# Holding the weight transfers until the first quarter of x is in

### What is the reference?

```python
def reference(x, W_K, W_Q, W_V, W_O, W1, b1, W2, b2):   # x: (4, 1024, 128) f32, 16 heads of 64
    xn = layernorm(x)
    k, q, v = (einsum('ihd,bpd->biph', W, xn) for W in (W_K, W_Q, W_V))
    scores = einsum('biph,biqh->biqp', k, q)                  # causal mask, then
    attn = softmax(masked(scores) / sqrt(64), axis=-1)
    z = einsum('biph,biqp->biqh', v, attn)
    s = einsum('df,bqf->bqd', W_O, flat(z))
    g = silu(relu(xn @ W1 + b1) @ W2 + b2)                    # 128 -> 512 -> 128
    return x + s * g
```

### What does the change do?

One wait is put into SyncE's program, behind its two issues of x and ahead of all other issues: it goes on when all of the first quarter, `x[0]`, has landed. Nothing else differs.

```diff
             for n in (0, 2):
                 sp.dma_start(x_nat[:, n * EACH:(n + 1) * EACH, :], x[n]).then_inc(x_in[n], 16)
+            sp.wait_ge(x_in[0], 16)
             sp.dma_start(w_raw[:, 0, FIRST], wqkv[0][:, FIRST]).then_inc(first_in, 16)
             sp.dma_start(w1_raw, w1).then_inc(w1_in, 16)
             sp.dma_start(w_raw[:, 0, OTHERS], wqkv[0][:, OTHERS]).then_inc(w_in[0], 16)
```

### What did one profiled run look like?

How to read it: one execution, slowest core, us unless ns; L and a number is a source line. 1 busy time by engine, 2 the same in 40 slices (tenths; PEclk the granted TensorE clock), 3 DMA queues, 4 the chain that set the end, 5 groups by cost and what they waited for, 6 DMA issues and landing times.

```text
span 152.3 us, 3275 instructions; the slowest of 8 cores (151.2 to 152.3 us)
## 1 busy us (share of the span) xinstructions
PE 145.6 (96%) x1180; PEld 103.9 (68%) x1180; DVE 107.0 (70%) x287; ACT 99.2 (65%) x191; POOL 89.7 (59%) x87
## 2 busy tenths in 40 slices
PE   6699999999999999999999999999999999999991
PEld 4486887478558648856888585878676575975580
DVE  1765988368999999857885929597775549832564
ACT  3389964997668537858977798947686636941010
POOL 7258000006828896058712699998999699699230
PEclk9999999999999999999999999999999999999998
DMA  4898000000000000000100011010001100212202
GB/s 103 209 292 319 16 4 2 2 18 0 4 6 13 4 0 15 4 0 17 58 17 11 0 28 60 21 55 19 5 0 44 49 1 1 72 22 70 72 0 69
DMA packets 6523, 6.49 MB, mean 43 GB/s; under 512 B 3020, under 2 KB 4588, under 8 KB 6508
## 3 DMA queue, kind: packets, MB, share of 16 engines
q1 hardware_dynamic: 6220, 6.03, 13.7%
q10 hardware_dynamic: 288, 0.26, 0.6%
HBM read 5.41 MB, written 0.29 MB: 37 GB/s over the span
## 4 chain that ended last, share of the span: by engine, by line
PE 89%; ACT 4%; DMA 2%; DVE 2%; issue 1%; DVEq 0%
PE z_ps L642 20%; PE pair L618 19%; PE pair L601 9%; PE pair L628 6%; PE pair L497 5%; PE pair L506 4%; PE pair L502 4%; PE pair L664 4%; PE pair L566 3%; PE pair L652 3%; PE pair L567 3%; PE pair L568 2%; DMA tokens<-x 2%; PE pair L642 2%; ACT less_max L703 1%; PE pair L682 1%
## 5 line engine op out<-in xcount | busy, mean ns | idle before, releaser
L474 POOL TENSOR_TENSOR acc<-acc,prob 128x768 f32<-128x768 f32 (+5 forms) x44 | 52.7, 1199 | 11.8 <-DVE prob L930 7.4
L784 ACT ACTIVATE prob<-pair 128x896 f32<-128x896 f32 (+4 forms) x48 | 36.9, 814 | 11.6 <-PE pair L628 10.6
L642 PE MATMUL z_ps<-prob,vals 128*64 128x256 f32 (+7 forms) x240 | 32.1, 405 | 0.0
L912 DVE TENSOR_REDUCE part_max<-pair 128x2 f32<-128x1024 f32 x16 | 19.4, 1220 | 9.6 <-PE pair L601 9.4
L642 PEld LDWEIGHTS z_ps<-prob,vals 128*64 128x64 f32 x240 | 15.4, 136 | 14.6 <-issue 9.5
L905 DVE CUSTOM_DVE_ANT_0 pair<-pair,consts_sb,part_max 128x256 f32<-128x256 f32 (+1 forms) x32 | 18.3, 623 | 9.1 <-PE pair L601 8.1
L703 ACT ACTIVATE less_max<-turned 4x128 fp32r<-4x128 f32 x64 | 19.6, 307 | 5.9 <-DVE turned L985 5.1
L467 POOL COPY acc<-prob 128x128 f32<-128x128 f32 x8 | 2.3, 289 | 34.9 <-DVE prob L930 33.5
L618 PE MATMUL pair<-q_hi,k_hi 64*128 64x448 f32 (+7 forms) x128 | 21.0, 313 | 0.3 <-ACT gate L770 0.2
L618 PE MATMUL pair<-q_hi,k_lo 64*128 64x448 f32 (+7 forms) x128 | 20.9, 311 | 0.0
L618 PE MATMUL pair<-q_lo,k_hi 64*128 64x448 f32 (+7 forms) x128 | 20.9, 310 | 0.0
(11 more groups left out here) (103 smaller groups left out, 252.4 us busy)
## 6 DMA issues: line engine op xcount, KB each, us to landing
tokens<-recip_rows SPq DMA_DIRECT2D x14, 128.0 KB, 2.9
early<-wqkv SPq DMA_DIRECT2D x3, 384.0 KB, 8.7
wo_sb<-wo SPq DMA_DIRECT2D x1, 512.0 KB, 8.9
less_max<-less_max SPq DMA_DIRECT2D x8, 51.0 KB
tokens<-x ACTq DMA_DIRECT2D x2, 128.0 KB, 4.1
tokens<-x SPq DMA_DIRECT2D x2, 128.0 KB, 3.7
early<-w SPq DMA_DIRECT2D x1, 256.0 KB, 6.4
early<-wqkv SPq DMA_DIRECT2D x1, 256.0 KB, 6.6
```

The lines of the kernel that those rows point to most:

```text
L474: nc.gpsimd.tensor_tensor(a[:, :, q0:OWN], a[:, :, q0:OWN], prob[:, slot % RING, :, col:col + queries_of(j)], ALU.add)\
L642: last = mm(bank[lo_half(h), q0 % bank_queries(p):q0 % bank_queries(p) + q1 - q0], vals[(p // 2) % 2][:, j, (p % 2) * P + h * DH:(p % 2) * ...
L784: nc.scalar.activation(prob[:, slot % RING, :, 0:width], pair_of(e)[:, :, 0:width], ACT.Exp)\
L912: last = nc.vector.tensor_reduce(out=part_max[p % 2][:, :, t], in_=banks[:, :, 0:width], axis=AX_X, op=ALU.max)
```

### What were the times without the change?

| | |
|---|---|
| time, median of 3 runs | 154.98 us (154.06 to 174.41) |
| time of the profiled execution | 154.32 us, span of its slowest core 152.3 us |
| PE, share of the span busy | 96% (145.6 us) |
| DVE / ACT / POOL | 70% / 65% / 59% |
| moved from 0 to 22 us | 3.59 MB of 6.49 MB |
| granted TensorE clock | 0.995 to 1.000 on all cores |

### Did it help?

Slower: a run takes 0.51% more time than it did.

| | before | after |
|---|---|---|
| time, median of 22 runs each | 155.25 us (lowest 154.06) | 155.68 us (lowest 154.89) |
| time, median of the runs that the ratio takes | 154.75 us (14 runs) | 155.65 us (20 runs) |
| ratio | | 1.0051, 95% interval 1.0028 to 1.0075 |
| span of the profiled execution, slowest core | 152.3 us | 153.8 us |
| spans, median of the two dies | 151.6, 151.7 us | 153.1, 152.5 us |

The held weights make the kernel slower by 0.5%, about 0.8 us.

The account below looks back on a forecast made before the run. Transfers bound the start, and TensorE, without a break from about 10 us, keeps any delay. 154.6 us before + 1.5 us for chunk 1 - 0.1 us = 156.0 us, range 154.6 to 157.7 us.

Parts of the forecast that it names:

- What bounds the start: Kernel start: transfers set the pace, DMA engines 96% busy between 9 and 11 us; TensorE keeps any hold-up to the end.
- Which transfer matters: Early weight transfers: first weights, w1 and rest of chunk 0 have over 1 us of slack each; chunk 1 has none.
- How much later the weights land: SyncE's queue: issues move by 2.8 us, landings by less, since weights stood behind x; 1.9 us taken for every weight.
- What of it reaches TensorE: Chunk 1's rounding, eviction and split: 1.9 - 0.1 = 1.8 us later, less some 0.3 us other work: about 1.5 us.
- The sum: Whole kernel: 154.6 us before, plus 1.5 us for late chunk 1, minus 0.1 us, giving 156.0 us.
- What x gains: Loading of x at the start: x0 leads its own queue, so it gains at most 0.2 us.
- Contention with the weights: Start: without weights x's quarters land 0.8 us sooner, landings slip only 0.9 us; time 153.8 us, no separate chance given.

### Why was the prediction right in direction and too large in size?

**The main cause.** The changed kernel is slower by 0.51% (interval 0.28 to 0.75) because the second chunk of the Q, K and V weights, "chunk 1", lands later, and TensorE has to stand for it. With no wait in the queue and chunk 1 put behind two other transfers the kernel took 1.5% more (0.9% on the cores that kept their clock) and showed the same waits; with chunk 1 alone issued ahead of the wait, its first product on TensorE came 0.9 of the lost 1.2 us sooner; with the wait put where the transfer queue still held work, chunk 1 was in time and no loss was seen (first product 14.34 us against 14.27 us; ratio 0.996, 0.986 to 1.006).

**What bounds the start: right.** The prediction said that TensorE has no slack behind 10 us and keeps what it loses there. In every kernel whose cores kept their clock in this stretch, the first exponential of the first pair of heads came 16.2 us behind the first product of chunk 1.

**Which transfer matters: right.** It said that the first weights, w1 and the rest of chunk 0 have slack and chunk 1 has none. Before, chunk 1 landed 0.0 to 0.5 us (mean 0.2 us) ahead of its rounding. After the change ScalarE waited up to 1.6 us for chunk 1; with the first weights 1.3 us late and chunk 1 early, the first product of chunk 1 moved by 0.3 us only.

**How much later the weights land: mis-sized, and this is the step that failed.** It took 1.9 us for every weight. Between the two profiled executions chunk 1 was issued 2.0 us later (mean of eight cores, 3.5 and 5.5 us) and landed 1.3 us later (10.9 and 12.1 us). The prediction had the 2.8 us between issues from the one core whose x came late, at 4.46 us, and that core made the time before. Over the cores x is in at 3.35 to 4.46 us before, median 3.48 us, and 3.33 to 4.10 us after, so the hold is shorter on most. The other part, 0.7 us, is what stood in line anyway. Nor did all issues move alike: that of `wo`, the last but one, moved by 1.4 us (6.05 to 7.49 us).

**What of it reaches TensorE.** The prediction took off 0.1 us of slack and 0.3 us of other work that TensorE finds. Of the 1.3 us some 1.0 us came through to the first product of chunk 1 (means 14.37 and 15.40 us; the medians, 14.27 and 15.50 us, are 1.2 us apart). What was lost on the way is the slack of 0.2 us; behind that product nothing was taken up, as the constant 16.2 us shows.

**The sum: almost twice the truth.** It had 1.4 us; the ratio is worth 0.8 us, the medians of the runs that the ratio takes differ by 0.9 us (154.75 and 155.65 us), and the cores' mean span rose by 0.6 us (152.0 to 152.6 us). That 156.0 us lies near the time measured is no proof of the term, which is 1% of the whole. The profiled pair alone would bear the forecast out: on the slowest cores of the two executions chunk 1 landed at 11.6 and 13.5 us, its first product came 1.5 us later (15.06 and 16.57 us), and the time rose by 1.5 us (154.32 to 155.83 us). But the execution before was a quick one (mean span 151.6 us against 152.0 us over all) and the one after a slower one (152.8 against 152.6 us). With ScalarE's order changed and SyncE's program as in these two, chunk 1 landed at 11.4 us without the hold and at 11.7 us with it (means of eight cores), 0.35 us later. The shift differs that much from pair to pair; the mean of the two, 0.8 us, is of the size of the loss, but four executions are few to rest it on.

**What x gains: right.** At most 0.2 us was allowed. The first quarter took 2.9 us from issue to landing before and 2.8 us after (means of eight cores), with 2.6 us as the quickest in both, and the quarters on ScalarE's queue 3.6 us and 3.5 us. Contention with the weights, the way in which the time could have ended lower, hardly showed.

**What the transfers lost.** In the stretch from 4 to 7 us the cores moved 191 GB/s before and 131 GB/s after, 180 KB less; with the wait only ahead of chunk 1, 196 GB/s. The wait does not end when data could flow again: on the slowest core the first 128 KB of weights were issued at 4.09 us, x's packets ran out by 4.6 us, no packet at all moved from 4.6 to 5.0 us, and these weights were in at 8.0 us. In the kernel whose wait stands only ahead of chunk 1, four transfers were in line while SyncE waited, and on the core whose wait was longest, to 4.3 us, the transfers went on at 156 GB/s or more in each 0.4 us from 4 to 6 us.

**What was not in the prediction.** ScalarE's order has a part: with its rounding of chunk 1 put behind the eviction of the queries, TensorE started 0.05 us behind GpSimd's split and not 0.37 us. The kernel before has this gap too (0.39 us), so it is not what the wait costs; put into it alone, the new order gained nothing (ratio 1.0005, 0.9974 to 1.0037). In the changed kernel this brought the time to 0.998 of the kernel before (0.994 to 1.002), where chunk 1 landed 0.7 us sooner in the execution traced and ScalarE came to it about 1 us later, so that hardly any core waited for it; how much of the time is the order's stays open. With chunk 1 2 us late the new order gave nothing back (ratio 1.0196, 1.0147 to 1.0245).

### What carries over to other kernels?

A wait put ahead of issues costs by the time in which the transfer queue is empty, and the bill is paid by the transfer with the least slack, which may be the fifth in line. Find that transfer first: the one whose landing and first use lie together. Put the wait behind some transfers in line, if there must be one. Before sizing a delay from one core's rows, look at the spread over all cores: here the landing of x differed by 1.1 us among them.

### What did the runs show of the hardware?

- **A longer stall can cost twice.** Where chunk 1 came 2 us late, TensorE had about half of the time from 13 to 16 us idle, and on three of the eight cores traced, without a gap of more than 1.6 us, the granted clock then fell from 1.00 to 0.50 for about 3 us. Over six executions 20 of 48 cores had a lowered mean clock. At the lower clock 512-column products start 0.43 us apart instead of 0.23 us, and the spans of these 20 cores were 1.9 us longer. In the changed kernel, with a shorter stall, a lowered mean clock was seen on 5 of 168 cores, in the kernel before on 6 of 208, so it is not what the change costs. On cores of one execution with nearly the same stall some fell and some did not: TensorE was busy 0.56, 0.45 and 0.55 us of each us from 13 us on where the clock fell, and 0.32, 0.51 and 0.50 us on a core where it stayed. The Trainium skill, "TensorE: Matmul & The Clock Gate", section "What's actually happening", has the engine's clock at one of two levels, 2.4 or 1.2 GHz, set by how busy it has been, and the moment of change as varying from run to run; the granted clocks of 1.00 and 0.50 agree.
- **The landing of the first quarter of x differs by over a microsecond among cores**, 3.2 to 4.5 us from the start over all kernels, and the late cores change from one execution to the next. With the hold it moves the issue of all weights as well: chunk 1 was issued at 5.1 to 5.3 us on six cores and at 6.2 and 6.4 us on the two late ones. What makes it late was not tried.
- **Between an issue and its first packet about 1 us passed.** The first quarter of x was issued at 0.74 us on every core, and no packet moved before 1.6 us, before the change and after it. With the hold the first weights were issued at 3.46 us on one core and at 4.09 us on another; no packet moved there from 4.0 to 4.4 us and from 4.6 to 5.0 us, once x's had run out.
